# Moved rows copy and zero fills, warm-up matmuls ahead of the last stage, and a reordered last stage

## The chip, the cores and the metric

The kernel runs on one core of one Trainium2 chip. The metric is the device time of one execution in microseconds (us), the median of several runs; a shorter time is better. One execution was also recorded by the hardware profiler, and every duration below is from that record.

## What is computed

Sixteen sequences of 128 tokens with 128 features pass through four residual blocks, each behind a normalization:

```python
x = x + recurrent(layernorm(x), ctx, ctx)         # 128 steps, each state needs the one before
x = x + experts(layernorm(x))                     # 24 experts, the best 2 of each token, d_ff 512, gelu
x = x + cross_attention(layernorm(x), ctx, lens)  # softmax over ctx, tanh(out projection)
x = x + ffn(x)                                    # see below

# inside recurrent, one step:
r = decay * r + kt * vt
inp = (qt * r) @ Wi.T + bi
gate = sigmoid(inp @ Wg.T + bg)
state = tanh((gate * state + (1 - gate) * inp) @ A.T + inp @ Bm.T)
out = state @ Wo.T + bo

# inside ffn, one sequence (16 heads of 8, attention between the heads of one token):
att = softmax(einsum('bthd,btgd->bthg', q, k) / sqrt(8))
x = x + (einsum('bthg,btgd->bthd', att, v) @ Wo + bo)
gate = softmax(rmsnorm(x) @ Wg + bg)              # 8 experts, all of them used
x = x + einsum('btd,edf,bte->btf', rmsnorm(x), We, gate)
```

## The kernel before

All engines run programs written out by hand, one block for each engine, and meet only at semaphores. An engine takes its instructions strictly in the order of its program. There are three stages.

**First stage, the recurrence.** A loop over n from FIRST to STOP with n = 8 j + k: j is a tile of 128 columns (8 time steps of 16 sequences), k the step in it. Each step is one chain: TensorE multiplies `gs` by `AT` (L691, `gs,wpk`), ScalarE takes the tanh (L491, `sT`), VectorE multiplies by the gate (L1012, `gs`). Beside the chain each k has its share of the work for neighbouring tiles: L742 transposes, the input and gate products, the output projection of the tile before at k = 0 (this one reads `rows`, the biases as three bfloat16 rows), layer norm, router scores, the ranks of the tokens in their experts, `p_kw` at k = 4 and `p_v` at k = 6 (two products with `ctxT` for the third block). `keep_warm(n)` issues n matmuls of 128x512 bf16 on `onesb` and `lower` into a bank that nobody reads; its rows read `lower,onesb`. GpSimd computes the reciprocal roots (L393, L397), scatters each token's row into `lists` in DRAM, one list for each expert (L406, two indirect DMAs for each tile), and adds the residual (L411). The bias rows go through DRAM once: VectorE splits them (`split_rows`), then SyncE stores them (L316), waits, and loads them again as `rows` (L318), and only behind that stands the load of all expert weights `wx` (L319, 12 MB).

After the last step comes the drain: the last tiles are scored, ranked and scattered, VectorE makes the table `tab` of tiles by expert, and blocks of zeros are written behind each expert's list (`zero_fill`, a register load and a DMA for each of 24 experts). `FILL_AT = (0, 2, 4, 10, NE)` shares them out: SyncE 2, ScalarE 2, GpSimd 6, and SyncE the other 14 two at a time behind the loads of tiles 3 to 9 (L350 to L354).

**Second stage, the experts.** 55 tiles of 128 rows. SyncE loads tile j into `xin` (L349; the values come from `tab`), TensorE transposes it (L785), multiplies by w1 (L691 `tiles_a,wbuf`, 8 matmul passes) and, after ScalarE's gelu (L539), by w2 (`wbuf,rT`, 8 passes); VectorE copies the tile in (L1134), the expert's weights from `wx` to `wbuf` (L1143), and the result out (L1148); GpSimd scatters it to `said` (L423). At tile 2 VectorE also waits for `bqkv` (semaphore `ld_bqf`, L1170), which GpSimd loads at L416 behind its zero fills.

**Third stage, cross attention and ffn,** one sequence t at a time, in a software pipeline: each engine runs a loop over i, and an operation written with `seq(i - 5)` works on sequence i - 5. VectorE runs 28 iterations. Its four large operations for each sequence are `qk` in two halves (L1212) and `pv` in two halves (L1205), 128x1024 each. All names of tiles in this stage are rooms in `wx`. At the start SyncE and ScalarE each load half of `said` back (L290). The gate-weighted experts' outputs `wg` (128x1024) are folded to 128x512 (the half sum): by GpSimd for t < 13 (L457), by VectorE for t = 13 to 15 (L1307). TensorE transposes by a matmul with `ident` (L826).

## Time and profile before

| what | us |
|---|---|
| median of 3 runs (445.26 to 447.93) | 447.55 |
| the profiled execution, its device time | 445.73 |
| its span in the profile | 444.1 |
| mean granted TensorE clock | 0.949 of full |

The span runs from the first to the last instruction; what lies around it is 1.6 us. A row of a timeline gives the start, the duration, the engine, the line of the kernel, the operation, output<-input, and how many instructions were merged; in brackets the idle time of the engine ahead of it and what ended it. PEld is TensorE's weight load. "PEclk" is the clock granted to TensorE, 1.00 being 2.4 GHz and 0.50 being 1.2 GHz.

### The profile page before, as it was taken

The page shows a single profiled execution, that of the slowest core. Times are in us where ns is not written, and L with a number is a line of the kernel's source. Part 1 is how long each engine was busy: PE and PEld are TensorE (multiplying, and loading weights), DVE is VectorE, ACT ScalarE, POOL GpSimd, SP SyncE. Part 2 cuts the span into 40 slices and gives each one's busy share as a digit, 9 for nine tenths or more (in the row PEclk, how much of TensorE's full clock was granted, in tenths as well). Part 3 has the DMA queues.
Part 4 walks back from the last instruction along what each step waited for, and adds up shares of the span by engine and source line. Part 5 has one row for each costly group of instructions (what it writes and reads, how often), then busy time and mean ns, then how long its engine had stood idle before and what let it go on. Part 6 is the DMA issues. An engine that isn't in the chain of part 4 may idle for free. (4 is left out here: it accounts for less than half of the span.)

```text
span 444.1 us, 10389 instructions
## 1 busy us (share of the span) xinstructions
PE 397.6 (90%) x2765; PEld 323.8 (73%) x2765; DVE 334.0 (75%) x1334; ACT 245.1 (55%) x987; POOL 211.1 (48%) x239
## 2 busy tenths in 40 slices
PE   6799999999998786899999991698899999999985
PEld 2586677676764385899999991476778888887863
DVE  6657777777756483688777762589999999999973
ACT  2323333333331353555556662677798888877675
POOL 2012634444446542576555552123457677666530
PEclk9769998989999999999999996579999999999999
DMA  7799940001011432352222215100000000000000
GB/s 247 180 409 411 387 124 26 30 26 32 19 37 42 108 85 74 78 164 76 73 73 73 69 40 155 54 1 2 0 3 7 8 7 12 10 7 13 9 12 24
DMA packets 25714, 35.61 MB, mean 80 GB/s; under 512 B 4548, under 2 KB 18474, under 8 KB 25402
## 3 DMA queue, kind: packets, MB, share of 16 engines
q1 hardware_dynamic: 21242, 26.31, 18.4%
q0 software_dynamic: 3312, 7.21, 5.0%
q10 hardware_dynamic: 1104, 1.45, 1.0%
q8 instruction: 23, 0.38, 0.4%
q14 instruction: 33, 0.27, 0.2%
HBM read 25.53 MB, written 9.42 MB: 79 GB/s over the span
## 5 line engine op out<-in xcount | busy, mean ns | idle before, releaser
L826 PE MATMUL bank<-ident,wx 128*128 128x128 f32 x608 | 79.7, 279 | 17.2 <-ACT wx L631 12.3
L826 PEld LDWEIGHTS bank<-ident,wx 128*128 128x128 f32 x608 | 70.7, 144 | 30.0 <-issue 16.4
L539 ACT ACTIVATE rT<-bank,wbuf 128x128 f32<-128x128 f32 x220 | 62.9, 368 | 52.3 <-PE bank L691 52.3
L423 POOL DMA_INDIRECT said<-tiles_a,rows_y x55 | 59.0, 1072 | 53.2 <-DVE rows_y L1136 35.4
L691 PE MATMUL bank<-lower,onesb 128*128 128x512 bf16 x192 | 66.9, 406 | 2.9 <-POOL lower L376 2.1
L491 ACT ACTIVATE sT<-bank 128x16 f32<-128x16 f32 x128 | 23.6, 184 | 83.1 <-PE bank L691 83.1
L691 PE MATMUL bank<-wbuf,rT 128*128 128x128 f32 x440 | 58.3, 275 | 0.4 <-ACT rT L539 0.3
L691 PE MATMUL bank<-tiles_a,wbuf 128*128 128x128 f32 x440 | 58.4, 276 | 0.3 <-DVE tiles_a L1134 0.3
L691 PEld LDWEIGHTS bank<-gs,wpk 128*128 128x128 f32 x256 | 41.5, 203 | 21.2 <-DVE gs L1012 17.0
L691 PEld LDWEIGHTS bank<-wbuf,rT 128*128 128x128 f32 x440 | 53.5, 192 | 0.8 <-ACT rT L539 0.8
L691 PE MATMUL bank<-gs,wpk 128*128 128x16 f32 x256 | 49.3, 269 | 5.3 <-DVE gs L1012 4.0
L691 PEld LDWEIGHTS bank<-tiles_a,wbuf 128*128 128x128 f32 x440 | 53.4, 192 | 0.6 <-DVE tiles_a L1134 0.5
L1012 DVE TENSOR_TENSOR gs<-gate,sT 128x16 f32<-128x16 f32 x127 | 24.4, 192 | 34.1 <-ACT sT L491 31.6
L1143 DVE COPY wbuf<-wx 128x1156 f32 x55 | 42.2, 767 | 9.9 <-issue 7.6
L1212 DVE TENSOR_TENSOR wx<-wx 128x1024 f32<-128x1024 f32 x32 | 44.0, 1375 | 1.4 <-ACT wx L644 1.4
L1205 DVE TENSOR_TENSOR wx<-wx 128x1024 f32<-128x1024 f32 x32 | 39.1, 1222 | 0.0
L691 PEld LDWEIGHTS bank<-lower,onesb 128*128 128x128 bf16 x192 | 29.1, 159 | 9.2 <-POOL lower L376 2.1
L691 PE MATMUL bank<-we,wx 128*128 128x512 f32 (+1 forms) x96 | 34.2, 473 | 0.0
L468 POOL TENSOR_TENSOR wx<-wx,mhalf 128x2 f32<-128x2 f32 x16 | 12.5, 778 | 44.1 <-DVE wx L1238 44.1
L406 POOL DMA_INDIRECT lists<-xn_row,sloti x16 | 16.6, 1039 | 34.8 <-DVE sloti L1103 34.4
L691 PE MATMUL bank<-tiles_a,wpk 128*128 128x128 f32 x128 | 28.0, 303 | 0.4 <-DVE tiles_a L1029 0.3
L1148 DVE TENSOR_TENSOR tiles_a<-bank,wbuf 128x128 f32<-128x128 f32 x55 | 16.0, 290 | 16.2 <-PE bank L691 14.9
(228 smaller groups left out, 833.8 us busy)
## 6 DMA issues: line engine op xcount, KB each, us to landing
wx<-in_wx SPq DMA_DIRECT2D x1, 12336.0 KB, 35.7
xin<-lists SPq DMA_DIRECT2D x55, 64.5 KB
wx<-in_b SPq DMA_DIRECT2D x1, 1536.0 KB, 40.4
lists<-dec SPq DMA_DIRECT2D x16, 64.5 KB, 1.7
ctxT<-in_ctxT SPq DMA_DIRECT2D x1, 1024.0 KB, 7.6
res_dram<-x SPq DMA_DIRECT2D x16, 64.0 KB
x<-res_dram POOLq DMA_DIRECT2D x1, 1024.0 KB, 5.7
out<-x SPq DMA_DIRECT2D x16, 64.0 KB, 1.5
```

What stands on the lines that cost most here:

```text
L406: pool.indirect_dma_start(lists[:, :], bass.IndirectOffsetOnAxis(ap=sloti[:, k, i:i + 1], axis=0), source[:, i, :], None).then_inc(scatter ...
L423: pool.indirect_dma_start(said[:, :], bass.IndirectOffsetOnAxis(ap=rows_y[:, o % 8:o % 8 + 1], axis=0), yS[:, o % 4, :], None).then_inc(st ...
L468: g.tensor_tensor(r45[:, p, :], ve4[:, p, 0:4:2], mhalf[:], ALU.pow).then_inc(d_r45, 1)
L491: s.activation(sT[:, t * B:(t + 1) * B], bank[t // STEPS % 2][:, t % STEPS * B:(t % STEPS + 1) * B], ACT.Tanh).then_inc(state_ok, 1)
L539: ins = s.activation(hT[:, j % 2, tcol(c)], bank[2 + j % 2][:, tcol(c)], ACT.Gelu, bias=wbuf[:, j % 3, W_B1 + c:W_B1 + c + 1])
L691: return nc.tensor.matmul(o, l, r, start=start, stop=stop, skip_group_check=True)
L826: return nc.tensor.matmul(o, i, ident[:], start=start, stop=True, is_transpose=True, skip_group_check=True)
L1012: v.tensor_tensor(gs[:, (t + 1) % 2, :], gate[:, m % 3, n * B:(n + 1) * B], sT[:, t * B:(t + 1) * B], ALU.mult).then_inc(gs_ok, 1)
L1143: v.tensor_copy(wbuf[:, j % 3, :], wx[:, bass.ds(e, 1), :].rearrange("p a c -> p (a c)")).then_inc(s_w, 1)
L1148: v.tensor_tensor(yS[:, j % 4, :], bank[4 + j % 2][:, 0:D], wbuf[:, j % 3, W_B2:WX], ALU.add).then_inc(s_y, 1)
L1205: return v.tensor_tensor(o, w, vv, ALU.mult)
L1212: return v.tensor_tensor(o, q, kk, ALU.mult)
```

## The change

- **Rows copy.** Store and load of the bias rows move from SyncE's queue to GpSimd's, at iterations j = -2 and -1 of its loop. SyncE goes straight on to the expert weights.
- **p_kw and p_v** are computed one tile later (and their copies on ScalarE).
- **Scatters.** A scatter of GpSimd also waits for the step (`gs_ok`) two to four steps into the next tile.
- **Ranks.** VectorE keeps one running table `endrow` where it kept `total` and added `ecap`: two operations for each tile where three stood, two fewer after the loop; the last tiles' slots are computed at other steps.
- **Warm-up.** In the drain 7, 6 and 4 `keep_warm` matmuls become 6, 6, 4 and one is dropped; the 24 ahead of the second stage become 14; 42 are added between the second and third stage; `fill(i)` puts 2 (i < 3) or 1 (i < 5) behind each group of TensorE in the first iterations of the third stage.
- **Zero fills.** `FILL_AT` becomes (0, 2, 4, 8, 14, NE): GpSimd 10 in place of 6, and SyncE the other 10 one at a time behind the loads of tiles 3 to 12.
- **Third stage.** Every engine's loop is in another order, with other PSUM rooms, and some operations one or two iterations later. All half sums are on VectorE, GpSimd has none.

```diff
-FILL_AT = (0, 2, 4, 10, NE)
+FILL_AT = (0, 2, 4, 8, 14, NE)
-        DRAIN_FILL = {2: 7, 9: 1, 12: 6, 18: 4}
+        DRAIN_FILL = {2: 6, 12: 6, 18: 4}
...
-            sp.wait_ge(rows3, 1)
-            sp.dma_start(rows_dram.rearrange("k (p c) -> p k c", p=RP), rowb).then_inc(st_rows, 16)
-            sp.wait_ge(st_rows, 16)
-            sp.dma_start(rows, rows_dram).then_inc(ld_rows, 16)
             sp.dma_start(wx[:, :, 0:W_B2], a["wx"]).then_inc(ld_moe, 16)
...
                 if j == FILL_AT[3]:
-                    sp.wait_ge(st_zero[0], 16 * (FILL_AT[1] + NE - FILL_AT[3]))
+                    sp.wait_ge(st_rows, 16 * (2 + FILL_AT[4] - FILL_AT[3]))
+                if j == FILL_AT[4]:
+                    sp.wait_ge(st_zero[0], 16 * (FILL_AT[1] + NE - FILL_AT[4]))
                 sp.dma_start(xin[:, u, :], lists[bass.ds(row_j, P), :]).then_inc(ld_in[u], 16)
-                if 3 <= j < 10:
-                    for e in range(FILL_AT[3] + 2 * (j - 3), FILL_AT[3] + 2 * (j - 2)):
...
+                if 3 <= j < 3 + NE - FILL_AT[4]:
+                    zero_fill(sp, FILL_AT[4] + j - 3, st_zero[0])
...
+                if j == -2:
+                    pool.wait_ge(rows3, 1)
+                    pool.dma_start(rows_dram.rearrange("k (p c) -> p k c", p=RP), rowb).then_inc(st_rows, 16)
+                if j == -1:
+                    pool.wait_ge(st_rows, 16)
+                    pool.dma_start(rows, rows_dram).then_inc(st_rows, 16)
...
                     for k, source in enumerate((xn_row, xn_row2)):
+                        if (n := (j + 1) * STEPS + 2 * k) <= T:
+                            pool.wait_ge(gs_ok, n)
...
-            zero_fill(pool, 2, st_zero[2])
+            for e in range(FILL_AT[2], FILL_AT[4]):
+                zero_fill(pool, e, st_zero[2] if e < FILL_AT[3] else st_rows)
             pool.wait_ge(p_o, TILES)
             pool.dma_start(bqkv[:, 0:3 * D], a["bqkv"]).then_inc(ld_bqf, 16)
...
-                if (t := seq(i - 10)) is not None and t < LATE:
-                    p = t % 2
-                    pool.wait_ge(d_wgA, t + 1)
-                    pool.wait_ge(d_wgB, t + 1)
-                    g.tensor_tensor(wg[:, p, g512(0)], wg[:, p, g512(0)], wg[:, p, g512(1)], ALU.add).then_inc(d_half, 1)
...
-                if k == 6 and (b := tile(j)) is not None:
+                if k == 6 and (b := tile(j - 1)) is not None:
                     ge(pe, s_v, b)
                     pe.wait_ge(ld_d, 48)
...
             pe.wait_ge(s_wkv, 1)
-            keep_warm(24)
-            pe.wait_ge(s_kw, TILES)
+            keep_warm(14)
...
             pe.wait_ge(cw2_ok, TILES)
+            keep_warm(42)
...
+            def fill(i):
+
+                if i < 5:
+                    keep_warm(2 if i < 3 else 1)
...
-                    v.tensor_tensor(rank[:], bank[6][:, P + NE:P + 2 * NE], total[:], ALU.add)
-                    chain(v.tensor_tensor(total[:], bank[6][:, P:P + NE], total[:], ALU.add))
-                    v.tensor_tensor(rank[:], rank[:], ecap[:], ALU.add).then_inc(rank_ok, 1)
+                    before = (ecap, endrow)[i > 0]
+                    v.tensor_tensor(rank[:], bank[6][:, P + NE:P + 2 * NE], before[:], ALU.add)
+                    v.tensor_tensor(endrow[:], bank[6][:, P:P + NE], before[:], ALU.add).then_inc(rank_ok, 1)
...
+                if (t := seq(i - 12)) is not None:
+                    p = t % 2
+                    dve.wait_ge(d_wgA, t + 1)
+                    dve.wait_ge(d_wgB, t + 1)
+                    v.tensor_tensor(wg[:, p, g512(0)], wg[:, p, g512(0)], wg[:, p, g512(1)], ALU.add).then_inc(d_half, 1)
```

The order on SyncE (SP) in the second stage, between the loads of tiles 3 and 4. L349 is a load, L353 a zero fill, and the `TENSOR_LOAD` ahead of each fetches its address. Before:

```order
L349 DMA xin<-lists 128x129
L352 TENSOR_LOAD endrow_i
L352 ISA x2
L353 ISA
L353 DMA lists<-dec 32x516
L352 TENSOR_LOAD endrow_i
L352 ISA x2
L353 ISA
L353 DMA lists<-dec 32x516
L337 TENSOR_LOAD tab
L337 ISA x2
L349 ISA
```

The same place now (L346 is the load, L281 the fill, inside `zero_fill`):

```order
L346 DMA xin<-lists 128x129
L280 TENSOR_LOAD endrow_i
L280 ISA x2
L281 ISA
L281 DMA lists<-dec 32x516
L332 TENSOR_LOAD tab
L332 ISA x2
L346 ISA
L346 DMA xin<-lists 128x129
```

One fill stands between two loads where two stood, and the pattern lasts for ten tiles where it lasted for seven.

The order on VectorE (DVE) in the middle of the third stage, from the softmax's reciprocal to the second pair of large operations. Before (L1244 is `pn`, L1205 `pv`, L1212 `qk`, L1254 the subtraction of the maximum):

```order
L1229 RECIPROCAL wx<-wx 128x16
L1232 SCALAR_TENSOR_TENSOR x<-wx,routeD,x 128x128
L1238 TENSOR_SCALAR wx<-eps,wx 128x2
L1244 TENSOR_TENSOR wx<-wx 128x256
L1249 BN_STATS wx<-x 128x6
L1254 TENSOR_TENSOR wx<-bank,wx 128x256
L1260 BN_AGGR wx<-wx 128x2
L1205 TENSOR_TENSOR wx<-wx 128x1024
L1268 TENSOR_TENSOR xn_row<-bank,xn_row 128x128
L1277 TENSOR_SCALAR wx<-wx 128x1
L1212 TENSOR_TENSOR wx<-wx 128x8x128
```

Now (L1300 is the half sum, L1306 `pn`, L1232 `qk`, L1225 `pv`):

```order
L1283 RECIPROCAL wx<-wx 128x16
L1288 TENSOR_TENSOR wx<-bank,wx 128x256
L1295 BN_AGGR wx<-wx 128x2
L1300 TENSOR_TENSOR wx<-wx 128x512
L1306 TENSOR_TENSOR wx<-wx 128x256
L1312 RECIPROCAL wx<-wx 128x1
L1232 TENSOR_TENSOR wx<-wx 128x8x128
L1225 TENSOR_TENSOR wx<-wx 128x1024
L1325 TENSOR_SCALAR wx<-eps,wx 128x2
L1329 BN_STATS wx<-x 128x6
L1333 TENSOR_TENSOR xn_row<-bank,xn_row 128x128
```

The half sum has come in as one more operation of each iteration from the twelfth on, and `qk` and `pv` now follow one another directly at this place, with the add of the projection (L1268 before, L1333 now) behind both.

## Rows read from the trace of the kernel before

**Rows 1.** Busy time of each engine in stretches: count in brackets, granted clock, DMA share, GB/s

```profile
17.00:30.00 13.00, 11.49 (x49) 9.61 (x50) 7.15 (x33) 3.03 (x14) 1.21 (x2) 0.50 0.71 267
...
153.00:177.00 24.00, 18.22 (x148) 16.44 (x146) 14.82 (x49) 9.53 (x34) 8.38 (x8) 1.00 0.32 82
177.00:264.00 87.00, 85.64 (x769) 85.45 (x768) 66.21 (x214) 51.56 (x181) 51.62 (x51) 1.00 0.29 82
...
277.00:293.00 16.00, 11.51 (x38) 8.10 (x39) 9.38 (x40) 10.80 (x44) 3.51 (x6) 0.50 0.13 51
```

**Rows 2.** Timeline of the recurrence, all engines: its start, and two later steps

```profile
13.59 0.42 SPq L316 DMA_DIRECT2D rows_dram<-sT  x1
...
20.66 0.18 ACT L491 ACTIVATE sT<-bank 128x16 f32<-128x16 f32 x1 [0.74 <-PE bank L691]
...
22.20 0.26 PE L691 MATMUL bank<-rows_all,ones 3*128 3x128 bf16 x1 [1.16 <-DMA rows_all<-rows_dram]
...
23.46 0.18 ACT L491 ACTIVATE sT<-bank 128x16 f32<-128x16 f32 x1 [2.10 <-PE bank L691]
...
24.56 0.18 ACT L491 ACTIVATE sT<-bank 128x16 f32<-128x16 f32 x1 [0.91 <-PE bank L691]
...
111.25 0.18 ACT L491 ACTIVATE sT<-bank 128x16 f32<-128x16 f32 x1 [0.44 <-PE bank L691]
...
112.13 0.18 ACT L491 ACTIVATE sT<-bank 128x16 f32<-128x16 f32 x1 [0.53 <-PE bank L691]
```

**Rows 3.** Timeline of the second stage's start, TensorE, GpSimd and VectorE

```profile
148.14 5.35 PE L691 MATMUL bank<-lower,onesb 128*128 128x512 bf16 x24 [0.75 <-ACT wqkv L526]
...
152.46 0.50 POOL L283 DMA_DIRECT2D lists<-dec  x1 [0.66 <-issue]
...
156.81 0.21 DVE L1170 COPY sT<-sT 1x128 f32<-1x128 f32 x1
```

**Rows 4.** DMA issues of 143 to 160 us: size, median us to landing

```profile
sT<-in_bqkv POOLq DMA_DIRECT2D x1, 1.5 KB, 2.3
```

**Rows 5.** SyncE's timeline in the second stage

```profile
159.50 0.37 SPq L349 DMA_DIRECT2D xin<-lists  x1
...
162.81 0.37 SPq L349 DMA_DIRECT2D xin<-lists  x1
```

**Rows 6.** TensorE's timeline at the end of the second stage

```profile
262.21 0.14 PEld L785 LDWEIGHTS bank<-ident,xin 128*128 128x128 f32 x1
...
264.11 0.97 PEld L691 LDWEIGHTS bank<-tiles_a,wbuf 128*128 128x128 f32 x8
```

**Rows 7.** ScalarE's timeline, third stage: softmax exponentials of sequences 0 and 3

```profile
279.37 0.40 ACT L625 ACTIVATE wx<-wx 128x128 f32<-128x128 f32 x1 [0.74 <-DVE wx L1312]
...
292.50 0.39 ACT L625 ACTIVATE wx<-wx 128x128 f32<-128x128 f32 x1
```

**Rows 8.** Timeline of one VectorE iteration, with GpSimd's half sum beside it

```profile
344.57 0.34 DVE L1332 SCALAR_TENSOR_TENSOR x<-wx,routeD,x 128x128 f32<-128x128 f32 x1
...
349.86 1.27 POOL L457 TENSOR_TENSOR wx<-wx 128x512 f32<-128x512 f32 x1
...
350.35 1.87 DVE L1212 TENSOR_TENSOR wx<-wx 128x1024 f32<-128x1024 f32 x1
...
353.48 0.34 DVE L1332 SCALAR_TENSOR_TENSOR x<-wx,routeD,x 128x128 f32<-128x128 f32 x1
```

**Rows 9.** Third stage, groups by line and shape: count, busy us, mean ns

```profile
L1212 DVE TENSOR_TENSOR wx<-wx 128x1024 f32<-128x1024 f32 x32 | 44.0, 1375 | 1.4 <-ACT wx L644 1.4
L1205 DVE TENSOR_TENSOR wx<-wx 128x1024 f32<-128x1024 f32 x32 | 39.1, 1222 | 0.0
L1268 DVE TENSOR_TENSOR xn_row<-bank,xn_row 128x128 f32<-128x128 f32 x16 | 4.6, 289 | 5.2 <-PE bank L691 5.0
L1272 DVE TENSOR_TENSOR x<-x,xn_row 128x128 f32<-128x128 f32 x3 | 3.0, 1014 | 0.1
L1307 DVE TENSOR_TENSOR wx<-wx 128x512 f32<-128x512 f32 x3 | 2.1, 686 | 0.2
```

More of the change, by code:

```diff
@@ L327, in _ @@
             sp.wait_ge(endrow_ok, 1)
-            zero_fill(sp, 0, st_zero[0])
+            for e in range(FILL_AT[0], FILL_AT[1]):
+                zero_fill(sp, e, st_zero[0])
             sp.wait_ge(tab_ok, 1)
@@ L520, in _ @@
             act.wait_ge(endrow_ok, 1)
-            zero_fill(act, 1, st_zero[1])
+            for e in range(FILL_AT[1], FILL_AT[2]):
+                zero_fill(act, e, st_zero[1])
             act.wait_ge(ld_moe, 112)
@@ new lines, in _ @@
+                    act.wait_ge(d_o, t + 1)
+                    ge(act, d_x3, t - 1)
+                    s.activation(t3[:, p, :], bank[2][:, 0:128], ACT.Tanh).then_inc(d_tanh, 1)
+                if (t := seq(i - 11)) is not None:
+                    p = t % 2
+                    act.wait_ge(d_weB, t + 1)
+                    act.wait_ge(d_gexp, t + 1)
+                    ge(act, d_moe, t - 1)
+                    for e in range(4, NX):
+                        ins = s.activation(wg[:, p, tcol(e)], bank[7][:][:, tcol(e - 4)], ACT.Copy, scale=ge8[:, p, e:e + 1])
+                    ins.then_inc(d_wgB, 1)
@@ L1218, in _ @@
             for i in range(0, B + 12):
+                if (t := seq(i - 1)) is not None:
+                    p = t % 2
+                    dve.wait_ge(d_mv3, t + 1)
+                    ge(dve, d_r3, t - 1)
+                    v.tensor_scalar(ve3[:, p, :], mv3[:, p, 1:2], EPS, None, ALU.add).then_inc(d_var3, 1)
+                if (t := seq(i - 3)) is not None:
+                    p = t % 2
+                    dve.wait_ge(d_exp, t + 1)
+                    ge(dve, d_p, t - 1)
+                    v.reciprocal(rc1[:, p, :], sm1[:, p, :]).then_inc(d_rc, 1)
@@ new lines, in _ @@
+                if (t := seq(i - 2)) is not None:
+                    p = t % 2
+                    dve.wait_ge(d_score, t + 1)
+                    ge(dve, d_exp, t - 1)
+                    v.tensor_tensor_reduce(out=scm[:, p, :], in0=bank[0][:, 384:512], in1=padded[:, t, :], scale=1.0, scalar=3e38,
+                                           op0=ALU.add, op1=ALU.min, accum_out=mx1[:, p, :]).then_inc(d_min, 1)
+                if (t := seq(i - 8)) is not None:
+                    p = t % 2
+                    own.need(sum_ok[t])
+                    ge(dve, d_pn, t - 1)
+                    rec_ok[t] = own(v.reciprocal(rec16[:, p, :], sum16[:, p, :]))
```

523 lines of the change are left out of this document (248 added, 275 removed).

## The prediction

> **What bounds the kernel now.** I read the page's slices and then the busy times by stretches, which cut the span into three stages with different limits. In the recurrence one chain of TensorE, ScalarE and VectorE sets the end: a step takes 0.88 us at full clock (111.25 to 112.13) and 1.10 us at 0.50 (23.46 to 24.56) [rows 2]. From 17 to 30 us the granted clock is 0.50, the 1.2 GHz level [rows 1]. Inside that stretch one step takes 2.80 us (20.66 to 23.46): TensorE waits for the bias rows, which land only then: their store was issued at 13.59, the load had to wait for it, and the first product on them starts at 22.20, 8.6 us later [rows 2].
>
> In the experts' stage the reader is to see two paces. From 177 to 264 us TensorE is busy 85.6 of 87 us, its weight loads as well; from 153 to 177 it is busy 18.2 of 24 [rows 1]. The end of the stage shows TensorE's own pace: tile to tile 1.90 us (262.21 to 264.11) [rows 6]. The start shows SyncE's: from one tile load to the next 3.31 us (159.50 to 162.81), with two zero fills in between [rows 5], so each of the three costs 1.10 us of its queue. So for seven tiles the issuing queue is the bound, and what it loses there TensorE cannot win back.
>
> In the last stage VectorE is the bound once it is full. Before that it starts at the low clock: 0.50 from 277 to 293 us [rows 1], because TensorE had nothing to do while the results were loaded back. The exponential of sequence 0 starts at 279.37, that of sequence 3 at 292.50 [rows 7]. A full iteration takes 8.91 us (344.57 to 353.48) [rows 8].
>
> **The change part by part.** All sums are made on the profiled execution, 445.73 us (span 444.1 and 1.6 around it).
>
> 1. Rows copy. The stall goes: 2.80 becomes about 1.10 at the low clock [rows 2], a gain of 1.7 us. Nothing else is late at that step: the rows are wanted at 20.66, and a store issued up to 12.0 is in time even if it all takes 8.6 us again. SyncE had sixteen loads ahead of it; GpSimd's place for it lies ahead of the first step. The low clock is left alone by the edit, but TensorE's idle 1.16 us within it is gone; if the clock comes back some five steps sooner, that is 5 times 0.22, 1.1 us. Bounds 0 (it comes back at 30 as now) and 3 (all 14 steps at full clock); I take 1.0. The bulk load of `wx` starts earlier, which nothing in the recurrence asks for. Here GpSimd waits for the store inside its loop, and the reciprocal root of the next tile is queued behind that wait. The Trainium skill, "DMA: Bandwidth & Descriptors", section "Issuing engines are not separate DMA queues", says that transfers issued by different engines run on the same 16 DMA engines, so that a second issuing engine saves little more than issue time. By that rule the copy would again take 8.6 us, as the sum assumes, and GpSimd would stand some 5 of them inside its loop; the sum by the rule is the same while the next tile's root has that much slack, and up to 3 us less where it has none. Sum of this part: 2.7.
>
> 2. p_kw and p_v one tile later, and the scatters' added wait. Each tile does the same work as before; I take 0. In the drain they fall beside the scoring of the last tile. The scatters' wait counts a step that VectorE has usually passed by then. Bounds: -1 to +1.
>
> 3. Drain and warm-up. VectorE's path from the last count to the table loses three small operations of about 0.2 us each, 0.5 us. Dropping ten of the 24 warm-up matmuls takes about 2 us of TensorE's queue from before tile 0; but the next part shows that tile 3 waits elsewhere, so I count neither.
>
> 4. Zero fills. SyncE now does one fill for each load: 2.2 us a tile for ten tiles (22 us) where it took 3.31 for seven and then 1.9 for three (28.9 us). If nothing else was late this gives 6.9 us, and the shorter warm-up up to 1 more. What is late next: GpSimd does ten fills, not six, before it issues `bqkv`. A fill takes 0.66 + 0.50 = 1.16 us of it [rows 3], so the issue of `bqkv`, right behind the last fill, moves from 152.96 to 157.6, or 157.1 with a drain that is 0.5 shorter, and it lands 2.3 us later [rows 4], at 159.4 to 159.9. VectorE asks for it at tile 2, which it reached at 156.81 [rows 3] and will reach sooner. It then stands there, and behind it in its queue are the copy of tile 3's input and tile 3's weight copy, for which TensorE waits. I put 1.5 us for these small operations and the copies (an estimate: the weight copy is about as large as the 1.22 us `pv` half): tile 3's first matmuls start at about 160.8. From there TensorE runs at its own 1.90 us: 51 tiles times 1.90 is 96.9, so the last tile's start falls at 257.7 in place of 264.11 [rows 6], 6.4 us. Without the wait it would be 8 to 9. I take 7.0 for drain, warm-up and fills together. Bounds: 3 (the idle of TensorE, 3 us, also lowers the clock for two or three tiles) to 9 (no wait at all).
>
> 5. Warm-up of the last stage. 24 such matmuls take 5.35 us [rows 3], so 42 take 9.4 us: the wait for `said` and the first normalization. The start then runs at full clock. Between two exponentials stand four TensorE groups (transpose, score, transpose, output), each of at least the size for which a step's difference is 0.22 us [rows 2]: 0.9 us for each of four iterations, 3.5 us. The fillers behind the groups lie in gaps of about a microsecond; if they don't fit, each costs up to 0.4. Bounds 1 to 5.
>
> 6. Half sums. Thirteen more on VectorE; one is 0.686 us long by the group and takes 0.60 of the queue, since neighbours overlap: +7.8 us. In return GpSimd's go. Beside one of them (349.86) a `qk` half takes 1.87 us [rows 8], while the `pv` halves of the same shape take 1.22 on the mean [rows 9]; `qk`'s mean of 1.375 over 32 is (1.375 - 1.22) x 32 = 5 us of such stretching. The three late adds on VectorE last 1.014 us on the mean where an add of that size takes 0.289 [rows 9]: 2.2 us. I credit 7 of these 7.2. The Trainium skill, "SBUF — State Buffer", section "Who interferes with whom", has it that a VectorE instruction with two inputs in SBUF contends with a GpSimd one that reads SBUF, and that the later one blocks fully; the trace agrees with the blocking. By this rule the roots and adds that GpSimd keeps go on blocking, which is why I credit nothing beyond. Net -0.8.
>
> 7. The new order. VectorE now stands waiting for TensorE at the add of the projection, 5.0 us in all [rows 9]. The new order puts that add behind a `qk` and a `pv`. The last sequences have no such work left to fill a wait with; I credit 1.8 of the 5.0. New waits are not to be read from this trace. The iterations keep their depth of 12; `qk` runs one iteration later, which moves its 2.3 us from the start to the end. Bounds for the order: -4 (it gains every wait and the pipeline's ends) to +12 (0.6 us lost in each of 20 full iterations).
>
> Sum: 2.7 + 7.0 + 3.5 - 0.8 + 1.8 = 14.2 us. 445.73 - 14.2 = 431.5; the median of the runs shown stands 1.8 above the profiled one, so I forecast 447.55 - 14.2 = 433.3 us.
>
> **The rivals.**
> - *The half sums are not paid back.* VectorE is the bound of the full iterations, so 7.8 us of new work count in full, if `qk` goes on being stretched by what GpSimd keeps (it keeps the roots and the adds). Then the last stage gives 3.5 - 7.8 + 2 = -2.3 and the whole 2.7 + 7.0 - 2.3 = 7.4: 440.1 us. For it: GpSimd's other operations are there too. Against: the one stretched row has a half sum right beside it.
> - *The wait for `bqkv` is worse.* TensorE stands for 3 us or more and the clock falls as it did at 17 us; three tiles at half clock cost 1.9 us each, and the second stage gives 2 in place of 7: 438.5 us.
> - *The last stage gives more.* The order takes out all waits and shortens start and end by 4 more: 428 us.
> - *Slower.* VectorE's queue in the new order meets one result that is always late, say the transposed scores that its maximum needs, so that each full iteration waits. The other parts gain 13.2 us (2.7, 7.0, 3.5) and the half sums take 0.8 of it, 12.4; over 20 iterations the break-even is 0.6 us a wait. At 1.0 us: 447.55 - 12.4 + 20 = 455 us. For it: every distance between producer and consumer changed. Against: between `qk`'s second half and the next maximum lie two `pv` halves and a `qk` half of 1.2 us each and small operations, some 5 us in which the sums and the transposes can come.
>
> **How the numbers follow.** Forecast 0.60, with its own range 428.5 to 438; half sums not paid back 0.18; worse `bqkv` wait 0.10; more 0.08; slower 0.04. A measurement of this kernel tells about 1% from no change: 443.1 and 452.0 are the limits. The forecast, the `bqkv` case and the larger gain all lie below 443.1; of the first rival I leave 0.03 within 1%, of the slower one 0.01 within 1% and 0.03 above. Faster 0.93, same 0.04, slower 0.03. The range 427 to 441 takes in the first three cases and leaves out the tail of both ends.
>
> **What would show it.** In the changed profile: the step before tile 1's fifth product is near 1.1 us, not 2.8; loads of tiles 4 to 13 stand 2.2 us apart; VectorE idles 2 to 4 us ahead of the bias copy of tile 2, released by the DMA of `bqkv`; the clock is 1.00 from 268 us to the end; no `qk` above 1.4 us; a full iteration of VectorE is 8.8 to 8.9 us long, no less; the end of the experts comes 9 to 10 us earlier. It is wrong if the iteration is longer than 9.3 us, if the experts' stage ends less than 6 us earlier, or if VectorE's idle in the last stage has grown.

## The result, and the profile after

The changed kernel took 441.26 us (median of 5 runs, 439.66 to 443.49) beside 447.41 for the kernel before; the ratio is 0.9884 with a 95% interval of 0.9851 to 0.9917. It is faster by 6 us, not by the 14 that were forecast, and lies just above the range of 427 to 441. Measured once more later, beside other kernels, it took 439.33 us, inside that range, at a ratio of 0.9825 (0.9777 to 0.9873); beside their neighbours the two measurements gain 6.2 and 7.2 us, about half of the 14.2 that were forecast or less. The profiled execution took 443.49 us, the longest of the five, with a span of 441.8.

First the stretches of [rows 1], and the ten microseconds behind the first; the columns are the same.

```profile
17.00:30.00 13.00, 11.14 (x44) 8.48 (x45) 7.16 (x33) 2.68 (x12) 1.85 (x4) 0.50 1.03 399
30.00:40.00 10.00, 9.94 (x45) 7.78 (x44) 4.66 (x29) 2.69 (x14) 1.55 (x3) 0.50 1.02 410
153.00:177.00 24.00, 19.65 (x139) 17.90 (x138) 13.38 (x45) 9.26 (x33) 11.43 (x14) 0.85 0.40 96
177.00:264.00 87.00, 85.20 (x761) 84.68 (x760) 65.35 (x213) 50.55 (x178) 52.20 (x51) 1.00 0.29 82
277.00:293.00 16.00, 15.06 (x79) 8.24 (x77) 12.24 (x58) 12.32 (x50) 4.84 (x8) 1.00 0.26 80
```

The last row is as forecast: the clock is full where it was 0.50. Two others are not. The clock stays at 0.50 from 30 to 40 us, where the kernel before has it back:

```profile
30.00:40.00 10.00, 9.66 (x64) 7.22 (x64) 6.62 (x41) 3.78 (x20) 1.96 (x4) 0.97 1.02 411
```

And from 153 to 177 it is 0.85, where it was 1.00. The recurrence's timeline shows the rows copy at its new place:

```profile
7.07 0.95 POOL L390 DMA_DIRECT2D rows_dram<-sT  x1 [1.56 <-DVE sT L1012]
...
13.35 0.60 SPq L313 DMA_DIRECT2D wx<-in_wx  x1
...
16.59 0.59 POOL L393 DMA_DIRECT2D rows_all<-rows_dram  x1 [6.56 <-DMA rows_dram<-sT]
17.21 0.57 POOL L387 TENSOR_TENSOR rs<-ve,mhalf 128x1 f32<-128x1 f32 x1
17.82 0.34 DVE L1092 TENSOR_SCALAR tiles_a<-x,mv,rs 128x128 f32<-128x128 f32 x1 [0.83 <-POOL rs L387]
...
22.31 0.26 PE L690 MATMUL bank<-rows_all,ones 3*128 3x128 bf16 x1 [0.34 <-DMA rows_all<-rows_dram]
```

The store starts 6.5 us earlier than in [rows 2], and the first product on the rows starts at 22.31 instead of 22.20. GpSimd stands 6.56 us for the store, and the next tile's root, which ran at 13.38 before, runs at 17.21, so VectorE and then TensorE wait for it. The times from tanh to tanh show what that does: the step with the rows' product takes 1.99 us where it took 2.81, but the step that waits for the root (the sixth, "step 5" counted from 0) takes 2.95 where it took 2.19. Together they are 4.94 us, and were 5.00. In the second stage the reader is to follow one wait through three engines:

```profile
160.34 0.49 POOL L419 DMA_DIRECT2D sT<-in_bqkv  x1
...
163.20 0.21 DVE L1190 COPY sT<-sT 1x128 f32<-1x128 f32 x1 [4.85 <-DMA sT<-in_bqkv]
...
164.98 2.05 PE L690 MATMUL bank<-tiles_a,wbuf 128*128 128x128 f32 x8 [4.00 <-DVE tiles_a L1154]
...
168.53 0.42 PE L785 MATMUL bank<-ident,xin 128*128 128x128 f32 x1
```

The eight passes took 1.06 us for tile 2 in this same profile and take 2.05 for tile 3: the clock has fallen, and stands at 0.50 from 163.4 to 170.2 us. The experts end at 270.5 us, 2.5 us later than before (268.0), where 9 to 10 us earlier was forecast. The last stage's groups, against [rows 9] (L1232 is `qk`, L1225 `pv`, L1333 the add of the projection, L1300 the half sum, L1337 the three late adds):

```profile
L1225 DVE TENSOR_TENSOR wx<-wx 128x1024 f32<-128x1024 f32 x32 | 40.3, 1258 | 0.0
L1232 DVE TENSOR_TENSOR wx<-wx 128x1024 f32<-128x1024 f32 x32 | 38.7, 1208 | 0.3 <-ACT wx L578 0.3
L1300 DVE TENSOR_TENSOR wx<-wx 128x512 f32<-128x512 f32 x16 | 10.7, 668 | 0.2 <-ACT wx L596 0.2
...
L1333 DVE TENSOR_TENSOR xn_row<-bank,xn_row 128x128 f32<-128x128 f32 x16 | 4.5, 278 | 2.3 <-PE bank L690 2.3
...
L1337 DVE TENSOR_TENSOR x<-x,xn_row 128x128 f32<-128x128 f32 x3 | 0.9, 291 | 0.1
```

No `qk` is stretched, the late adds are short, and the wait at the add fell from 5.0 to 2.3 us. A full iteration is as long as before:

```profile
348.87 0.31 DVE L1355 SCALAR_TENSOR_TENSOR x<-bank,wx,x 128x128 f32<-128x128 f32 x1
...
357.75 0.32 DVE L1355 SCALAR_TENSOR_TENSOR x<-bank,wx,x 128x128 f32<-128x128 f32 x1
```

That is 8.88 us against 8.91 [rows 8].

### The profile page after: what moved, and what is told of

Same layout as the page of the kernel before. It is cut to its first block and busy times, and to the rows that moved or that the text cites. A ratio compares the mean times of both kernels' runs of the same rounds, so it can differ in the third digit from the quotient of the medians.

```text
span 441.8 us, 10542 instructions
## 1 busy us (share of the span) xinstructions
PE 412.4 (93%) x2828; PEld 331.1 (75%) x2828; DVE 332.5 (75%) x1329; ACT 243.9 (55%) x987; POOL 176.0 (40%) x232
## 5 line engine op out<-in xcount | busy, mean ns | idle before, releaser
L690 PE MATMUL bank<-lower,onesb 128*128 128x512 bf16 x255 | 86.3, 410 | 2.7 <-POOL lower L370 2.1
L827 PEld LDWEIGHTS bank<-ident,wx 128*128 128x128 f32 x608 | 69.0, 141 | 24.4 <-issue 9.1
L426 POOL DMA_INDIRECT said<-tiles_a,rows_y x55 | 60.7, 1104 | 46.5 <-DVE rows_y L1156 39.6
L690 PE MATMUL bank<-tiles_a,wbuf 128*128 128x128 f32 x440 | 60.2, 281 | 4.5 <-DVE tiles_a L1154 4.3
L690 PEld LDWEIGHTS bank<-gs,wpk 128*128 128x128 f32 x256 | 43.2, 211 | 21.5 <-DVE gs L1033 17.8
L690 PEld LDWEIGHTS bank<-tiles_a,wbuf 128*128 128x128 f32 x440 | 55.1, 197 | 5.4 <-DVE tiles_a L1154 4.7
L690 PEld LDWEIGHTS bank<-lower,onesb 128*128 128x128 bf16 x255 | 36.4, 149 | 14.3 <-issue 3.4
L1225 DVE TENSOR_TENSOR wx<-wx 128x1024 f32<-128x1024 f32 x32 | 40.3, 1258 | 0.0
L1232 DVE TENSOR_TENSOR wx<-wx 128x1024 f32<-128x1024 f32 x32 | 38.7, 1208 | 0.3 <-ACT wx L578 0.3
L452 POOL TENSOR_TENSOR wx<-wx,mhalf 128x2 f32<-128x2 f32 x16 | 11.2, 698 | 66.1 <-DVE wx L1325 66.1
L690 PE MATMUL bank<-we,wx 128*128 128x512 f32 (+1 forms) x96 | 35.7, 481 | 0.0
```

What stands on the lines that cost most here:

```text
L426: pool.indirect_dma_start(said[:, :], bass.IndirectOffsetOnAxis(ap=rows_y[:, o % 8:o % 8 + 1], axis=0), yS[:, o % 4, :], None).then_inc(st ...
L452: g.tensor_tensor(r45[:, p, :], ve4[:, p, 0:4:2], mhalf[:], ALU.pow).then_inc(d_r45, 1)
L690: return nc.tensor.matmul(o, l, r, start=start, stop=stop, skip_group_check=True)
L827: return nc.tensor.matmul(o, i, ident[:], start=start, stop=True, is_transpose=True, skip_group_check=True)
L1225: return v.tensor_tensor(o, w, vv, ALU.mult)
L1232: return v.tensor_tensor(o, q, kk, ALU.mult)
```

## The experiments

All profiles are compared by one table. It cuts each at two marks: the start of the last tanh of the recurrence, and the end of VectorE's last copy of an expert's result; "last stage" runs from there to the start of VectorE's last instruction, which writes the last output. Times in us from each one's own profile; the ratio is that of device times to the kernel before, measured on the same chip. The profile of a kernel is one execution and not always a typical one: that of the changed kernel is its longest of five, and e5's is its shortest (437.25 us, where the median is 441.66).

| kernel | last tanh | drain and experts | last stage | ratio (95%) |
|---|---|---|---|---|
| before | 135.79 | 132.20 | 173.79 | 1 |
| changed | 138.81 | 131.65 | 169.06 | 0.988 (0.985, 0.992) |
| e16 changed again | 138.49 | 128.37 | 168.45 | 0.983 (0.978, 0.987) |
| e5 rows on SyncE | 136.85 | 127.88 | 168.55 | 0.988 (0.983, 0.994) |
| e2 bias load first | 139.60 | 126.90 | 168.69 | 0.978 (0.973, 0.983) |
| e6 both | 138.91 | 126.25 | 168.57 | 0.976 (0.970, 0.982) |
| e7 before, rows on GpSimd | 135.96 | 133.55 | 172.34 | 0.998 (0.995, 1.002) |
| e19 before, p_kw late | 138.38 | 133.37 | 171.90 | 1.005 (1.002, 1.008) |
| e20 changed, p_kw back | 135.88 | 128.48 | 168.50 | 0.978 (0.974, 0.983) |
| e9 before, fills | 136.31 | 127.92 | 173.81 | 0.987 (0.980, 0.994) |
| e10 before, fills, bias first | 136.49 | 127.87 | 174.33 | 0.980 (0.975, 0.985) |
| e14 24 warm-ups | 138.71 | 127.96 | 168.55 | 0.978 (0.974, 0.983) |
| e17 24, bias first | 138.47 | 127.30 | 168.97 | 0.977 (0.973, 0.981) |
| e8 before, half sums | 137.41 | 132.37 | 172.48 | 0.997 (0.994, 1.000) |
| e13 half sums on GpSimd | 134.72 | 129.99 | 169.55 | 0.982 (0.977, 0.986) |
| e12 cold last stage | 136.93 | 131.31 | 169.54 | 0.983 (0.978, 0.988) |
| e11 early rows, bias first | 136.74 | 126.06 | 168.89 | 0.974 (0.968, 0.979) |
| e15 e11 and cold | 137.57 | 125.41 | 169.53 | 0.976 (0.972, 0.980) |
| e18 e11 and 24 | 137.64 | 127.98 | 168.42 | 0.977 (0.973, 0.980) |
| e21 e11 and p_kw back | 136.57 | 126.04 | 168.47 | 0.969 (0.964, 0.973) |

The control e16 is the changed kernel once more, and says how far ratios that were not measured side by side can be compared: the same kernel stood at 0.988 and at 0.983.

> The changed kernel as it is, as a control beside the next two. Its first measurement stood at 0.9884 of before [0.9851, 0.9917]; if comparisons between calls hold, it is there again within 0.4%. If it comes out at 0.982, the two us by which the kernels with 24 warm-up matmuls and without the last stage's warm-up lay under it are differences between calls and not of the kernels.

### The rows copy

e5 moves it back in the changed kernel, e7 makes that move alone in the kernel before:

```diff
-                if j == -2:
-                    pool.wait_ge(rows3, 1)
-                    pool.dma_start(rows_dram..., rowb)
-                if j == -1:
-                    pool.wait_ge(st_rows, 16)
-                    pool.dma_start(rows, rows_dram)
+            sp.wait_ge(rows3, 1)
+            sp.dma_start(rows_dram..., rowb)
+            sp.wait_ge(ld_rows, 32)
+            sp.dma_start(rows, rows_dram)
             sp.dma_start(wx[:, :, 0:W_B2], a["wx"])
```

> The changed kernel with the copy of the bias rows back on SyncE, ahead of the expert weights. Theory (GpSimd's wait for the store makes the second tile's root late, the long stall delays the clock's return by some 10 us): the step that took 2.95 us in the changed kernel takes 2.2, the stall at the rows' product is back at 2.8, the clock is full again at about 30 us in place of 40, and the last tanh stands at about 136.0 in place of 138.8; device time about 3 us under the changed kernel's, 438.3. Rival (the late return of the clock is chance, or comes from the weights' load being earlier or from other changes in the first stage): the last tanh stays at 138 or later and the time within 1 us of 441.3.

> The kernel before with one part of the change alone: the copy of the bias rows on GpSimd at j = -2 and -1. Theory: GpSimd's root of the second tile comes some 4 us late, the stall at step 5 grows from 2.2 to 3.0 us, the clock returns at about 40 us and the last tanh stands at 138.8 in place of 135.8: about 450.3 us, 3 us slower. Rival (the prediction's: 2.7 us faster): 444.7.

Neither holds. Step 5 moves the way the theory says (1.55 us in e5, 2.57 in e7), but the step with the rows' product moves against it (4.04 us in e5, 2.12 in e7), and the ratios are those without the edit: 0.988 beside 0.988, and 0.998 with 1 inside its interval. These intervals are some 3 and 1.6 us to either side, so a smaller effect of the copy's place is not excluded. In e5's timeline the rows' product starts only 0.5 us later than with GpSimd's copy, which was begun 7 us earlier:

```profile
13.94 0.42 SPq L314 DMA_DIRECT2D rows_dram<-sT  x1
...
19.53 0.26 SPq L316 DMA_DIRECT2D rows_all<-rows_dram  x1
...
22.83 0.26 PE L688 MATMUL bank<-rows_all,ones 3*128 3x128 bf16 x1 [2.39 <-DMA rows_all<-rows_dram]
```

The reason is in the list of DMA issues of the changed kernel from 6 to 30 us (KB, median us to landing):

```profile
rows_all<-in_wkv SPq DMA_DIRECT2D x1, 96.0 KB, 9.9
...
rows_dram<-sT POOLq DMA_DIRECT2D x1, 1.6 KB, 9.2
rows_all<-in_bd SPq DMA_DIRECT2D x1, 0.2 KB, 7.3
...
rows_all<-rows_dram POOLq DMA_DIRECT2D x1, 1.6 KB, 5.6
```

At 7 us a store of 1.6 KB takes as long as a load of 96 KB beside it, and the load at 16.59 is issued behind 12 MB of `wx`, in front of which it stood on SyncE (there 3 us, from 19.12 to 22.20). The DMA engines show the same: from 16 to 22 us they are 0.30 to 0.41 busy in the kernel before, and 1.04 to 1.06, that is all the time, in the changed one. A fixed time for the copy, 8.6 us wherever it is issued, was the wrong assumption: it took 15. The Trainium skill, "DMA: Bandwidth & Descriptors", section "Issuing engines are not separate DMA queues", says that another issuing engine gives no further DMA engines. The runs agree: issued by SyncE at the same time (e11, below) the store takes up to 9.4 us, the time until the load behind it is issued.

e11 has the copy on SyncE as soon as the rows are made, ahead of `wkv`, `bd`, `we` and the rest, and the bias load first:

```diff
             sp.dma_start(x[:, 8:16, :], xv[:, 8:16, :]).then_inc(ld_x[2], 16)
+            sp.wait_ge(rows3, 1)
+            sp.dma_start(rows_dram..., rowb)
+            sp.wait_ge(ld_rows, 32)
+            sp.dma_start(rows, rows_dram)
             for t_, n in ((wkv, "wkv"), (bd, "bd"), (we[:], "we")):
```

> The changed kernel with the bias load ahead of the fills, and the rows copied by SyncE as soon as they are made, ahead of its loads of the router and expert-stage weights. Theory (what held the rows was first a place behind seven loads on SyncE, then on GpSimd a store of 9.3 us and a load of 5.7 in the stream of the expert weights): the rows land by 17 to 18 us, no step waits for them, step 5 takes 1.6 us, tile 1 ends at about 29.5 instead of 31.3 to 32.5; time 1 to 2.5 us under the kernel with the bias load first, 435.5. Rival (a clock that stays low longer takes it back, or the copy takes as long there): 437.

```profile
7.29 3.43 SPq L309 DMA_DIRECT2D rows_dram<-sT  x1
...
16.70 0.26 SPq L311 DMA_DIRECT2D rows_all<-rows_dram  x1
...
20.32 0.28 PE L688 MATMUL bank<-rows_all,ones 3*128 3x128 bf16 x1
```

No bracket behind the product: nothing waits. The step takes 1.61 us, GpSimd's root is in time as well (step 5 takes 1.56), and the tanh that follows tile 1 starts at 29.9 us, where it started at 32.1 on the mean of seven profiles with the late copy on SyncE and at 31.8 on the mean of nine with GpSimd's. So about 2 us could be had, but not from the place that the change chose. Of the 2.81 us of the rows' step in the kernel before 1.2 were waiting, not 1.7, since without any wait it takes 1.61 and not 1.10; the rest comes from step 5. The load is issued at 16.70 us, so the rows are not there by 17 to 18 as expected, and the clock returned at 38 us in this profile. In device time the early rows are not told apart: 0.974 beside 0.978 and 0.976 for e2 and e6, with intervals of some 0.005 to either side.

### The late return of the clock

In e6, with the rows on SyncE, the clock came back at 40 us; in e7, with the rows on GpSimd, at 30. So their place alone does not set it.

> The changed kernel with the rows copy back on SyncE and the load of the biases ahead of GpSimd's zero fills. The second edit alone measured 437.57 us (0.978 of before). If the two losses are independent, the gains add: 437.6 less about 3 is 434.6 us, ratio 0.971. If the rows copy's place costs nothing by itself, it stays at 437.6.

Sorted by profile it goes with the place of p_kw and p_v: of 13 profiles with them one tile later 8 have the clock back at 38 to 41 us ("at 40" here) and 5 at 30 to 33 ("at 30"); of 7 with the old place all have it at 30. From 17 to 30 us, ahead of the return, TensorE starts 49 matmuls in the kernel before and 44 in the changed one. e19 makes this move alone (with the waits that belong to it), e20 and e21 undo it:

```diff
-                if k == 4 and (b := tile(j - 1)) is not None:
+                if k == 4 and (b := tile(j - 2)) is not None:
...
-                if k == 6 and (b := tile(j)) is not None:
+                if k == 6 and (b := tile(j - 1)) is not None:
```

> The kernel before with one part of the change alone: p_kw and p_v (and their copies) one tile later. So far the profiled runs of the five kernels with the old place of p_kw all have the clock back at 30 us, those of twelve with the new place only four times, else at 40. Theory (the products that leave the low stretch are what held TensorE busy enough, so the return comes ten us later in most executions): the profiled run most likely returns at 40 us, its last tanh near 138.5, and the median is 1 to 2.5 us above before, ratio 1.003 to 1.006. Rival (chance): return at 30, ratio 0.998 to 1.001.

> The changed kernel with p_kw and p_v at their old place. Theory: clock back at 30 us, last tanh at 135.5 to 136.5 where the changed kernel's stood at 138.8 and 138.5, time 1 to 2.5 us under it (its two measurements are 0.988 and 0.9825). Rival: back at 40 us, no difference.

> The kernel with the rows copied early and the bias load ahead of the fills (0.9738 of before), with p_kw and p_v at their old place as well. Theory: the clock is back at 30 us and the last tanh stands at 134 in place of 136.7, device time 433.5 to 434.5, ratio 0.969 to 0.972. Rival: no difference, 0.974.

e19 is slower by 0.5% with an interval that leaves 1 out (449.21 us where 447.68 ran beside it). Its profile is one of the five at 30, against its theory, and yet the last tanh starts at 138.38 as expected: the step with the rows' product takes 4.75 us, and the clock falls three more times, for 3.4 us each. In e21 the clock is back at 31 us, but the last tanh stands at 136.57 and not at 134; its time, 434.00, is the expected one. e20's profile agrees with its theory, and its ratio lies below both of the changed kernel's, though its interval and e16's overlap:

```profile
17.00:30.00 13.00, 11.34 (x48) 9.45 (x49) 7.11 (x32) 3.03 (x14) 2.00 (x4) 0.50 1.03 395
30.00:40.00 10.00, 9.67 (x64) 7.26 (x63) 6.42 (x40) 3.71 (x20) 1.96 (x4) 0.98 1.03 410
```

Mean of the last tanh: 136.3 us in six profiles with the old place, 138.0 in ten with the late one (kernels with early rows left out): 1.7 us for a move that was costed at nothing.

How it costs them can be read from all 20 profiles. The part of the recurrence from the first tanh of tile 2 (at 30 to 33 us) to the last takes 103.4 us where the clock is at 0.50 for 3.4 us of it, 104.4 to 104.6 where it is for 6.8, and 107.0 to 107.3 where it is for 15.5: 0.31 us for each microsecond at the low level, and no profile is more than 0.25 us off that line. Kernels with the old place have 7.8 us of it there on the mean, those with the late one 12.8, which accounts for about 1.5 of the 1.7 us. So most of what the move costs goes with the clock. Why the clock stays low for longer is open. The number of matmuls from 17 to 30 us does not sort the profiles: e11 has 53 and the clock back at 38 us, e5 has 42 and e19 38 with the clock back at 32 and 33. And twelve of the thirteen profiles with the late place are of the changed kernel's family, so the return at 40 us may need another part of the change as well.

### The fills, the bias load and the warm-up

```diff
             pool.wait_ge(endrow_ok, 1)
+            pool.wait_ge(p_o, TILES)
+            pool.dma_start(bqkv[:, 0:3 * D], a["bqkv"])
             for e in range(FILL_AT[2], FILL_AT[4]):
                 zero_fill(pool, e, ...)
-            pool.wait_ge(p_o, TILES)
-            pool.dma_start(bqkv[:, 0:3 * D], a["bqkv"])
```

> The changed kernel with GpSimd's load of the biases ahead of its ten zero fills in place of behind them. Theory (this wait cost the second stage its gain): VectorE's idle of 4.85 us ahead of the bias copy is gone, TensorE's of 4.00 us too, the clock stays full after 155 us, tile 3 starts at about 160.8 in place of 165.0 and the experts end 4.5 to 6.5 us earlier, bounded by SyncE's loads; device time about 436. Rival (the zero fills' completion or GpSimd's queue holds the stage elsewhere, so that the wait only moves): the stage ends less than 2 us earlier, time above 439.

The wait is gone, and the clock stays full from 160 us on:

```profile
151.24 0.59 POOL L415 DMA_DIRECT2D sT<-in_bqkv  x1
...
158.97 0.21 DVE L1190 COPY sT<-sT 1x128 f32<-1x128 f32 x1
```

```profile
160.00:164.00 4.00, 4.00 (x36) 3.90 (x36) 3.61 (x10) 2.20 (x8) 2.62 (x4) 1.00 0.44 120
```

None of the eight profiles with the load in front has the clock at 0.50 between 160 and 180 us. Of the seven of the changed kernel's family with the load behind the fills six do, from within TensorE's idle of 2.2 to 4.0 us or shortly behind it: for 6.8 us in two of them (the idle 3.9 and 4.0) and for 3.4 in four. In the seventh, e20, TensorE stood idle for 2.8 us and the clock stayed.

Drain and experts take 129.6 us on the mean of six profiles with the load behind the fills (127.9 to 131.7) and 126.1 on the mean of five with it in front (125.4 to 126.9), all with 14 warm-ups: 3.5 us. e20, with the wait but without the low clock, has 128.5, so the wait by itself is some 2.4 of them. The four profiles with the fills as in the kernel before have 132.9. So the change as made gives 3.3 us here and would give 6.7.

In the kernel before, only the shares of the fills changed (e9), and with the bias load first as well (e10):

> The kernel before with one part of the change alone: the zero fills shared out anew (GpSimd 10, SyncE one for each of the loads of tiles 3 to 12); the bias load stays behind GpSimd's fills. Theory (the wait for the biases eats the gain): VectorE waits 4 to 5 us ahead of the bias copy of tile 2, the drain is unchanged, and drain plus experts take 131 to 133 us as in the kernel before (132.2): time within 1.5 us of before. Rival (the gain was eaten elsewhere in the changed kernel, by the shorter warm-up, say): they take 126 to 128, time about 5 us less, 441.5.

> The same with the load of the biases ahead of GpSimd's fills. Theory: no wait ahead of the bias copy, the experts take 110 to 111.5 us as in the two kernels with this edit so far (111.28 and 110.83), 3.5 less than before's 114.66, and device time 4 us under that of the run beside it. Rival (the bias load was not the cause): the same time as with the fills alone.

e9 misses its theory: 127.9 us, as low as the rival had it. VectorE waits 2.23 us there, not 4 to 5, since tile 0 starts 19.2 us behind the last tanh, where it is 16.0 in the changed kernel: there are 24 warm-up matmuls, and the clock fell to 0.50 under them, so that they took 7.0 us in place of 5.35. The wait ends at a fixed time behind GpSimd's fills, so a path that reaches it sooner only stands longer. Whether so short a wait costs anything is not settled. e10 has none and the same 127.9, but its warm-up met more of the low clock (8.2 us, tile 0 at 20.3), and from tile 0 to the end it takes 107.6 us against 108.7 in e9; the medians are 439.04 and 442.01 us, and the intervals overlap. The 4 us that e10's theory asks for are neither shown nor excluded. e14 puts the 24 back in the changed kernel, e17 does so without the wait:

> The changed kernel with 24 warm-up matmuls ahead of the experts, as before, in place of 14. Theory (the first tiles only run into the wait for the biases, so an earlier start is worth nothing and a later one costs nothing): tile 0 starts 1 to 4 us later, VectorE's wait ahead of the bias copy shrinks from 4.85 us by as much, and the clock falls less; drain plus experts 128 to 131.5 us, no longer than the changed kernel's 131.65; device time within 1.5 us of it or under it. Rival (the later start counts in full): 2 us above.

> The changed kernel with the bias load ahead of the fills and 24 warm-up matmuls. Theory (both mend the same wait; without the wait an earlier start is worth something again): no wait ahead of the bias copy, drain plus experts 127 to 128 us against 126.9 with 14, time 0 to 1.5 us above that kernel's, ratio 0.978 to 0.981. Rival (the 24 matmuls gain by themselves, whatever the wait): drain plus experts 124 to 125, ratio 0.973.

With 24 the wait is 3.08 us (3.6 to 4.9 in six profiles with 14), and drain and experts take 128.0 us (e14), no more than with 14, as the theory has it. That the 24 gain something there is not shown: 128.0 lies within the range of the profiles with 14, and the ratios 0.978 and 0.983 (e16) overlap. Without the wait 24 cost 1 us of stage (127.3 against 126.1), though not a time that can be told from e2's. e18 has the same for the better kernel (128.0 against 126.1, ratio 0.977 against 0.974):

> The rows copied early by SyncE, the bias load ahead of the fills, and 24 warm-up matmuls. By the theory of the kernel beside it, 0 to 1.5 us above the same kernel with 14 (ratio 0.9738): 0.974 to 0.977. Rival: 0.969.

### The last stage

e12 takes away the 42 matmuls and the fillers:

> The changed kernel without the 42 matmuls ahead of the last stage and without the fillers in its first iterations. Theory (the warm start is worth the difference between two clock levels in the first four iterations): the clock is 0.50 for the first 15 us of the stage as in the kernel before, from the experts' last add to the first add of the projection it takes 46 to 47 us in place of 44.2, and the time is 2 to 3.5 us above the changed kernel's, 444. Rival (the new order alone made the start shorter): 44.2 and 441.3.

```profile
280.00:284.00 4.00, 3.14 (x11) 1.97 (x10) 2.62 (x14) 2.79 (x13) 0.87 (x2) 0.50 0.03 11
284.00:288.00 4.00, 3.10 (x11) 2.27 (x12) 2.94 (x16) 3.21 (x15) 1.62 (x3) 0.50 0.00 0
```

The clock is low again (from 270.6 to 291.1 us), and yet the way from the experts' end to the first add of the projection takes 44.7 us; with the warm-up it takes 43.8 on the mean of twelve profiles (43.6 to 44.2), in the kernel before and its variants 45.9 (44.5 to 46.9). So the warm-up is worth 0.9 us in the new order. In the old order the low clock weighs more: the two profiles where it lasts 17 us from there take 44.7 us to that add, the four where it lasts 24 take 46.5. A warm start in the old order was not tried, so the split between the warm-up and the order is the one with the order changed first. The first four exponentials span 9.1 us at the low clock (278.98 to 288.12) and 8.6 at the full one (281.28 to 289.90), where the old order had 13.1 [rows 7]. In device time neither e12 nor e15 can be told from the kernel with it.

> The rows copied early by SyncE, the bias load ahead of the fills, and neither the 42 matmuls ahead of the last stage nor its fillers. By the kernel without them (stage start 44.67 us against 43.7 to 44.2) they are worth 0.5 to 1 us: 436.3 us, ratio 0.975. Rival (they are worth nothing or cost something, as that kernel's median of 439.95 against 441.26 would have it): 434.5, ratio 0.971.

e15's stage begins like e12's (44.65 us to that add), and its ratio of 0.976 is what the 0.5 to 1 us would give.

The half sums, on VectorE in the kernel before (e8) and on GpSimd in the changed one (e13):

```diff
-                if (t := seq(i - 11)) is not None and t >= LATE:
+                if (t := seq(i - 11)) is not None:
                     p = t % 2
-                    dve.wait_ge(d_half, t)
```

> The kernel before with one part of the change alone: the thirteen half sums on VectorE in place of GpSimd, at the place where the last three stand already. Theory (GpSimd's half sum stretches a qk half by 0.65 us, as long as the sum itself takes on VectorE): no qk half above 1.4 us, VectorE's full iteration stays 8.9 us within 0.1, time within 2 us of the kernel before. Rival (not paid back, the stretching comes from what GpSimd keeps): iterations of 9.5 us, 5 to 8 us slower.

> The changed kernel with the half sums of sequences 0 to 12 back on GpSimd, the last three on VectorE. On VectorE they were worth 1.0 us in the order of the kernel before (117.81 us from the first to the last add of the projection, 116.82 with them). Theory (the sum costs VectorE as much as its stretching did, in any order): a qk or pv half stands at 1.6 to 1.9 us beside it, iterations of 8.9 us, the stretch from first to last add takes 115.4 to 117.5 us, device time 0 to 2 us above the changed kernel's. Rival (the new order needs GpSimd free less than VectorE short): the stretch is 2 us shorter, 113.4, and the time with it.

In the old order `qk` falls from 1.375 to 1.215 us on the mean and the stretch from first to last add of the projection from 117.8 to 116.8 us: paid back with 1.0 over in this stretch (in device time 0.997, hardly to be told from 1). In the new order the theory was wrong about the how:

```profile
353.76 1.27 POOL L451 TENSOR_TENSOR wx<-wx 128x512 f32<-128x512 f32 x1
...
353.96 0.41 DVE L1277 TENSOR_REDUCE wx<-bank 128x16 f32<-128x256 f32 x1
...
355.66 1.21 DVE L1237 TENSOR_TENSOR wx<-wx 128x1024 f32<-128x1024 f32 x1
```

In the full iterations GpSimd's sum lies beside VectorE's small operations and stretches no large one; they take 8.3 to 8.8 us. Toward the end it does meet some: `pn`, 0.42 us elsewhere, takes 1.1 to 1.2 beside three of the sums, and one half of `pv` 2.18:

```profile
396.30 1.27 POOL L451 TENSOR_TENSOR wx<-wx 128x512 f32<-128x512 f32 x1
...
396.63 1.22 DVE L1312 TENSOR_TENSOR wx<-wx 128x256 f32<-128x256 f32 x1
```

And VectorE waits 4.9 us for the projection again (2.3 with the sums on it), and the stretch takes 116.2 us, not 115.4. The Trainium skill, "SBUF — State Buffer", section "Who interferes with whom", says that a VectorE instruction with at most one input in SBUF, outside certain modes, does not contend with GpSimd; the row at 353.96 agrees (0.41 us, the length that it has without a neighbour).

## Why the prediction was wrong

Its own terms, in us gained, against what the profiles' means and the runs give:

| term | forecast | measured |
|---|---|---|
| rows copy: stall 1.7, clock 1.0 | 2.7 | not to be told from 0 (e5, e7) |
| p_kw and p_v later | 0 | -1.7 (e19: -0.5%) |
| drain, warm-up, fills | 7.0 | 3.3 (0.6 in the profiled run, 3.8 in e16) |
| warm start of the last stage | 3.5 | 0.9 |
| half sums | -0.8 | 0.9 to 1.0 |
| new order | 1.8 | 2.8 |
| sum | 14.2 | 6.3 |

The 2.8 is what remains of the last stage's 4.7 us. The profiles bear it out: 1.2 lie ahead of the first add of the projection (45.9 against 44.7 us in e12), 1.5 between the first and the last (116.8 in e8 against 115.3). The sum agrees with the measured 6.2 us, but it is made of means over several kernels with a spread of 1 to 2 us each, so part of the agreement is luck.

*Rows copy.* The step that failed is "a store issued up to 12.0 is in time even if it all takes 8.6 us again". It took 15: the store ran among the loads of the start, and the load behind 12 MB of `wx`. The stall was also sized too high: a step of this kind without any wait takes 1.61 us at the low clock, not 1.10. GpSimd's queue behind the wait was named, and bounded at 3 us; the root did come 3.8 us late, but while the rows come at 22.3 anyway, the late root only moves the stall from one step to an earlier one (4.94 us for the two steps, 5.00 before).

*p_kw and p_v.* "Each tile does the same work as before; I take 0." True of the tiles, but the clock was left out: with the late place it is at 0.50 for 5 us more of the recurrence on the mean, and comes back 10 us later in 8 of 13 profiles. The bound was 1 us and the size is 1.7. Why the move costs clock stays open.

*Drain, warm-up and fills.* The mechanism was the one forecast: the issue of the biases came 10.5 us behind the table (160.34 and 149.83), where 10.2 were forecast; before it was 5.5 (152.97 and 147.43). What was mis-sized is what follows. Landing took 2.8 us, not 2.3; tile 3 started 15.2 us behind the table, not 13.4; and in TensorE's idle 4.00 us the clock fell, so that tiles 3 and 4 took 3.55 and 2.72 us (164.98 to 168.53, and on to 171.25) in place of 1.90. This is the mechanism of the rival "the wait for `bqkv` is worse", which had a chance of 0.10 and three slow tiles, not two. The first tiles of the changed kernel reach the wait earlier, and the drain and the warm-up had been counted only as harmless; they make the wait longer. Whether that costs time beyond what it saves is not shown (e14). And without the wait the part gives 6.7 us, not the 8 to 9 of the sum; where the rest is stays open. The pace of 1.90 us was read from two unlike rows, the weights of a transpose and of a w1 product [rows 6]; transpose to transpose it is 1.90 as well (260.31 to 262.21), so nothing follows from it.

*The last stage* came out at 4.7 us where 4.5 were forecast, and that is luck: no term of it was right. The warm start was priced as if each of four TensorE groups between two exponentials stood in the chain; e12 shows that in the new order four exponentials lose 0.5 us to the low clock. The half sums were paid back in full, and the order was undervalued: the first exponentials come closer together, and, with the half sums on VectorE, the wait at the add halves (it stays at 4.9 us in e13). That the iteration of 8.9 us would not change, and that the slower case would not come, was right. The time of 441.3 us lies next to the 440.1 of the rival "the half sums are not paid back", but not by its mechanism. The rival "the last stage gives more" was summed wrongly: 4 us more give 429.3, not 428.

## What to carry to other kernels

A small transfer has no length of its own: before moving one, read what the DMA engines carry at the new place and what will be issued in front of it. When more work is put ahead of a small load on a queue, move the load to the front of it, and mend the wait before shortening the path that leads to it, since arriving earlier at a wait that ends at a fixed time gains nothing. Where TensorE stands in such a wait, look at its clock behind it. Here the bias load in front, the early rows and the old place of p_kw make a kernel of 434.00 us (431.91 to 435.10), 0.969 of before (0.964 to 0.973), in place of the change's 0.983 to 0.988.

## What was not expected of the hardware

Every one of the 20 profiles has the clock fall to 0.50 between 15 and 20 us, and come back either between 30 and 33 or between 38 and 41 us; the later return came only in kernels with `p_kw` and `p_v` one tile later (8 profiles of 13). A low clock on TensorE cost the start of the last stage little in the new order (0.9 us over 20 us of it), and cost the recurrence 3.1 us over ten. GpSimd's 128x512 sum stretched a `qk` beside it to 1.87 us in six iterations of one order; in the other it met small operations, several of which read PSUM, and stretched nothing large until the last iterations.
